# Two causal attentions of a hybrid network: smaller head groups, projections inside the ring of score fills, normalisation with tokens on the partitions

### Which function is being tuned?

```python
x = x + _L0_attn_a_ref(_layernorm(x), wq, wk, wv, wo)   # 32 heads of 16, 8 kv heads
...
x = x + _L1_attn_a_ref(_layernorm(x), wq, wk, wv, wo)   # 32 heads of 16, 1 kv head
...
q = (x @ wq).reshape(b, s, NH, HD)
k = (x @ wk).reshape(b, s, NKV, HD)
v = (x @ wv).reshape(b, s, NKV, HD)
scores = jnp.einsum("bihd,bjhd->bhij", q, k) * SCALE
scores = jnp.where(causal, scores, min)
attn = jax.nn.softmax(scores, axis=-1)
out = jnp.einsum("bhij,bjhd->bihd", attn, v)
return out.reshape(b, s, NH * HD) @ wo
```

### Which lines change?

Groups have 8 heads instead of 16, so there are 8 of them and each has 22 fills. The projections take their PSUM banks from the ring of fills; K and Q of batch 0 come first, and the last four projections stand at units 2, 10, 18 and 26 of the loop. Each projection is written to DRAM per part and read back at once, with its own semaphores, and the first fill waits for one K and the eight heads of Q that it needs. Fills and nmt of later groups are spread over the loop, six units ahead. The three parts of the maxima are made on GpSimd. The products and denominators are copied out by ScalarE, transposed on TensorE so that tokens lie on partitions ("tq"), normalised there by VectorE with a reciprocal of 128 x 16 and a multiplication, and transposed back ("tb"). The output weights and the FFN weights are loaded behind the sixth projection.

```diff
-        split_q = {s: nc.dram_tensor(f"split_q{s}", [3, DIM, TOK], BF16, kind="Internal").ap() for s in KV}
-        split_k = {s: nc.dram_tensor(f"split_k{s}", [3, KV[s] * HD, TOK], BF16, kind="Internal").ap() for s in KV}
+            am[s].update(spl_out=[sem(f"spl_out{s}{i}") for i in range(2)], back_k=[sem(f"back_k{s}{b}") for b in range(BATCH)],
+                         back_q=[[sem(f"back_q{s}{b}{mm}") for mm in range(KC)] for b in range(BATCH)],
+                         mt_in=[sem(f"mt_in{s}{i}") for i in range(2)])
+        split_q = {s: nc.dram_tensor(f"split_q{s}", [HEADS, 3, HD, TOK], BF16, kind="Internal").ap() for s in KV}
+        split_k = {s: nc.dram_tensor(f"split_k{s}", [KV[s], 6, HD, TOK], BF16, kind="Internal").ap() for s in KV}
+        Q_ROWS = ((0, 3), (48, 2), (80, 1))
+        K_COPIES = ((0, 1, 2), (3, 4), (5,))
...
-        o_raw = at(35840, 2048).rearrange("p (r n) -> p r n", r=4)
-        den = at(2048, 1024).rearrange("p (r n) -> p r n", r=2)
+        o_raw = at(35840, 1024).rearrange("p (r n) -> p r n", r=2)
+        On = at(36864, 1024).rearrange("p (r q n) -> p r q n", r=2, q=NTB)
...
+        GH = 8
+        GROUPS = BATCH * HEADS // GH
...
+        NF = len(FILLS)
+        PROJ = [("k", 0, 0)] + [("q", m, 0) for m in range(KC)] + [("k", 0, 1)] + [("q", m, 1) for m in range(KC)]
+        NPJ = len(PROJ)
+        PER = GH // 4 * 8
+        UNITS = GROUPS * PER
+        LEAD = 6
+        LATE = {2: 6, 10: 7, 18: 8, 26: 9}
+        OUT_AT = {80: 0, 90: 1, 100: 2, 110: 3}
 
...
+            steps = [("proj", 0), ("proj", 1), ("proj", 2), ("v", 0), ("proj", 3)]
+            ahead = [("fill", g, f) if f < NF else ("nmt", g) for g in range(GROUPS) for f in range(NF + 1)]
+            steps += ahead[:8] + [("proj", 4)] + ahead[8:16] + [("proj", 5)] + ahead[16:NF + 1] + [("v", 1)]
+            done = NF + 1
+            for u in range(UNITS):
+                want = min(len(ahead), NF + 1 + -(-(u + LEAD) * (NF + 1) // PER))
+                steps.append(("st", u))
+                if u % 2 and u >= 3:
+                    v = (u - 3) // 2
+                    steps.append(("pv", v))
+                    if v >= 5 and v % 4 == 1:
+                        steps.append(("tq", v // 4 - 1))
+                    if v >= 11 and v % 8 == 3:
+                        steps.append(("tb", v // 8 - 1))
+                if u in LATE:
+                    steps.append(("proj", LATE[u]))
+                steps += ahead[done:want]
+                done = max(done, want)
+                if u in OUT_AT:
+                    steps.append(("out", OUT_AT[u]))
+            c = UNITS // 16 - 1
+            steps += [("pv", UNITS // 2 - 1), ("early", NTB), ("tq", 2 * c + 1), ("early", NTB + 1), ("tb", c)]
+            steps += [("early", NTB + 2), ("early", NTB + 3), ("next", 0)]
             steps += [("out", NTB + t) for t in range(NTB)]
             return steps
...
-        RING = [x for x in STEPS if x[0] in ("fill", "nmt", "out")]
+        RING = [x for x in STEPS if x[0] in ("proj", "fill", "nmt", "tq", "tb", "out")]
...
+        def split_writes(i):
+
+            return 6 if PROJ[i][0] == "k" else 3
+
+        def split_written(i):
+
+            return DMA * sum(split_writes(j) for j in range(i % 2, i + 1, 2))
+
+        def attention_sp(sp, s, later):
             m, kv = am[s], KV[s]
             for step in STEPS:
                 if step[0] == "proj":
                     i = step[1]
                     kind, mm, b = PROJ[i]
                     rows = kv * HD if kind == "k" else P
+                    tok = slice(b * SEQ, b * SEQ + SEQ)
+                    for level, made in enumerate((m["hi"], m["mid"], m["lo"])):
+                        sp.wait_ge(made, i + 1)
+                        for c in K_COPIES[level] if kind == "k" else (level,):
+                            dst = split_k[s][:, c, :, tok] if kind == "k" else split_q[s][HPC * mm:HPC * mm + HPC, c, :, tok]
+                            sp.dma_start(dst, spl[0:rows, i % 2, level, :]).then_inc(m["spl_out"][i % 2], DMA)
+                    sp.wait_ge(m["spl_out"][i % 2], split_written(i))
+                    if kind == "k":
+                        sp.dma_start(K6[0:96, 0:kv, tok], split_k[s][:, :, :, tok].rearrange("g c d n -> (c d) g n")
+                                     ).then_inc(m["back_k"][b], DMA)
+                    else:
+                        if i == 2:
+                            sp.wait_ge(xt_ready, NT * s + NT)
+                        for row, copies in Q_ROWS:
+                            src = split_q[s][HPC * mm:HPC * mm + HPC, 0:copies, :, tok].rearrange("h c d n -> (c d) h n")
+                            sp.dma_start(Q6[row:row + HD * copies, HPC * mm:HPC * mm + HPC, tok], src).then_inc(m["back_q"][b][mm], DMA)
+                    if i == 5:
+                        later()
...
-                    if i < LAG:
-                        transposes(pe, s, (NT - LAG + i,))
-                    pe.wait_ge(xt_ready, NT * s + (NTB if i == 0 else NT))
+                    a = ring_of(step)
+                    pe.wait_ge(xt_ready, NT * s + (NTB if i < 2 else NT))
                     w = a_wk_sb[:, :, 0:kv * HD] if kind == "k" else a_wq_sb[:, :, mm * P:mm * P + P]
-                    if i >= 4:
-                        pe.wait_ge(m["rest"], i - 3)
+                    if a >= NA:
+                        pe.wait_ge(m["ring"], a - NA + 1)
                     for k in range(KC):
-                        last = nc.tensor.matmul(PS[0:w.shape[2], 2 + (i + 2) % 4, :], w[:, k, :], XT[:, k, b * SEQ:b * SEQ + SEQ],
+                        last = nc.tensor.matmul(PS[0:w.shape[2], ABANKS[a % NA], :], w[:, k, :], XT[:, k, b * SEQ:b * SEQ + SEQ],
                                                 start=k == 0, stop=k == KC - 1)
-                    last.then_inc(m["prj_ps"], 1)
+                    last.then_inc(m["fill"], 1)
+                    if i < 2:
+                        transposes(pe, s, BEHIND[s][i])
...
+                        if g * GH % HEADS == 0:
+                            pe.wait_ge(m["back_k"][b], DMA)
+                        pe.wait_ge(m["back_q"][b][h0 // HPC], DMA * len(Q_ROWS))
+                    pe.wait_ge(m["ring"], a - NA + 1)
...
+                elif step[0] == "tq":
+
+                    i = step[1]
+                    a = ring_of(step)
+                    pe.wait_ge(m["ring"], a - NA + 1)
+                    pe.wait_ge(m["o_sb"], i + 1)
+                    for qt in range(NTB):
+                        last = nc.tensor.transpose(PS[:, ABANKS[a % NA], qt * P:qt * P + P], o_raw[:, i % 2, qt * P:qt * P + P], ident[:, :])
+                    last.then_inc(m["fill"], 1)
+                elif step[0] == "tb":
+
+                    c = step[1]
+                    a = ring_of(step)
+                    pe.wait_ge(m["ring"], max(a - NA, ring_of(("tq", 2 * c + 1))) + 1)
+                    for qt in range(NTB):
+                        last = nc.tensor.transpose(PS[:, ABANKS[a % NA], qt * P:qt * P + P], On[:, c % 2, qt, :], ident[:, :])
+                    last.then_inc(m["fill"], 1)
                 elif step[0] == "out":
                     t = step[1]
-                    if t < NTB:
-                        pe.wait_ge(m["ring"], ring_of(step) - NA + 1)
-                    pe.wait_ge(m["norm"], KC * (t // NTB + 1))
+                    a = ring_of(step)
+                    pe.wait_ge(m["ring"], max(a - NA if t < NTB else 0, ring_of(("tb", KC * (t // NTB + 1) - 1))) + 1)
+                    if t == 0:
+                        pe.wait_ge(m["wo"], DMA)
...
+                elif step[0] == "pv" and step[1] % 4 == 3:
+                    i = step[1] // 4
+                    act.wait_ge(m["pv"], step[1] + 1)
+                    if i >= 2:
+                        act.wait_ge(m["fill"], ring_of(("tq", i - 2)) + 1)
+                    nc.scalar.copy(o_raw[:, i % 2, :], PS[:, OB, :]).then_inc(m["o_sb"], 1)
...
+                elif step[0] == "tq":
+
+                    i = step[1]
+                    a = ring_of(step)
+                    dve.wait_ge(m["fill"], a + 1)
+                    o = PS[:, ABANKS[a % NA], :].rearrange("p (q j d) -> p q j d", q=NTB, j=4)
+                    own.done(nc.vector.reciprocal(rden[:, i % 2, :, :], o[:, :, :, HD]))
+                    nc.vector.tensor_tensor(On[:, i // 2 % 2, :, 64 * (i % 2):64 * (i % 2) + 64].rearrange("p q (j d) -> p q j d", j=4), o[:, :, :, 0:HD],
+                                            rden[:, i % 2, :, :].unsqueeze(3).broadcast_to([P, NTB, 4, HD]), ALU.mult
+                                            ).then_inc(m["ring"], 1)
+                elif step[0] == "tb":
+
+                    c = step[1]
+                    a = ring_of(step)
+                    b = c // KC
+                    dve.wait_ge(m["fill"], a + 1)
+                    if c == 1:
+                        for i in (NPJ - 2, NPJ - 1):
```

(174 more changed lines are left out.)

54 lines of the change are left out of this document (12 added, 42 removed).

### What does the profiler show before the change?

One profiled execution on the slowest core, in us unless ns is written; L12 is line 12 of the kernel. 1 busy time (PEld: TensorE's weight loads), 2 busy tenths in 40 slices (PEclk: granted clock), 3 DMA queues, 4 the chain that ended last, 5 costly groups with the idle time before them and its releaser, 6 DMA issues.

```text
span 1657.6 us, 21126 instructions
## 1 busy us (share of the span) xinstructions
PE 1317.0 (79%) x8500; PEld 626.0 (38%) x8500; DVE 1134.0 (68%) x1376; ACT 503.3 (30%) x808; POOL 636.9 (38%) x444
## 2 busy tenths in 40 slices
PE   7699999994576677984667678799899998978558
PEld 3345444431222222431222223435455444435444
DVE  3468855477999999469999995643788655003743
ACT  2025553116333332035333331111255531111111
POOL 6110103203988784008978872322100025001203
PEclk9899999996799999986999999898999999988558
DMA  6751111215000000023000003108421112574101
GB/s 214 161 84 28 28 28 23 79 45 211 6 6 14 6 7 13 26 96 133 13 7 6 7 0 54 53 2 158 68 42 29 26 24 77 94 128 68 20 3 51
DMA packets 78305, 88.64 MB, mean 53 GB/s; under 512 B 15968, under 2 KB 59840, under 8 KB 76032
## 3 DMA queue, kind: packets, MB, share of 16 engines
q1 hardware_dynamic: 77440, 86.90, 22.5%
q0 software_dynamic: 768, 0.39, 0.1%
HBM read 62.79 MB, written 15.70 MB: 47 GB/s over the span
## 4 chain that ended last, share of the span: by engine, by line
DVE 40%; PE 38%; issue 11%; DMA 5%; ACT 2%; SPq 2%; POOL 2%; DVEq 0%; ACTq 0%; POOLq 0%
DVE arena L1057 10%; DVE nmf L458 5%; DVE Wg L1057 5%; DVE arena L1061 4%; PE PS L384 4%; PE PS L367 4%; PE PS L842 3%; PE PS L821 3%; PE PS L696 3%; PE PS L338 3%; PE PS L574 3%; PE PS L1169 2%; DVE Wg L1061 2%; PE PS L311 2%; DMA heads_qkv<-arena 2%
## 5 line engine op out<-in xcount | busy, mean ns | idle before, releaser
L977 POOL TENSOR_TENSOR arena<-arena 128x1024 f32<-128x1024 f32 x84 | 252.9, 3031 | 46.2 <-PE PS L872 44.0
L938 ACT ACTIVATE PS<-arena 128x511 f32<-128x511 f32 x256 | 166.1, 681 | 304.5 <-DVE arena L1057 192.4
L872 PE MATMUL PS<-arena,ident 128*128 128x512 f32 x336 | 181.0, 666 | 91.9 <-DVE arena L1061 90.6
L458 DVE TENSOR_REDUCE nmf<-PS 128x1 f32<-128x384 f32 (+3 forms) x352 | 199.8, 633 | 33.6 <-PE PS L340 33.5
L439 ACT ACTIVATE arena<-PS 128x1024 f32<-128x1024 f32 (+3 forms) x256 | 174.6, 703 | 150.1 <-PE PS L369 149.7
L1057 DVE TENSOR_TENSOR_SCAN arena<-PS,arena 128x1024 f32<-128x1024 f32 x84 | 190.5, 2276 | 0.0
L872 PE MATMUL PS<-Wg,ident 128*128 128x512 f32 x176 | 96.7, 676 | 90.4 <-DVE Wg L1061 89.8
L338 PE MATMUL PS<-arena 96*128 96x384 bf16 (+3 forms) x512 | 131.3, 313 | 25.3 <-DMA arena<-split_q 13.5
L977 POOL TENSOR_TENSOR Wg<-arena 128x1024 f32<-128x1024 f32 x44 | 133.4, 3047 | 20.6 <-PE PS L872 20.3
L872 PEld LDWEIGHTS PS<-arena,ident 128*128 128x128 f32 x336 | 62.8, 204 | 201.9 <-DVE arena L1061 149.5
L367 PE MATMUL PS<-arena 99*128 99x256 bf16 (+3 forms) x512 | 124.1, 301 | 4.2 <-ACT arena L439 4.1
(11 more groups left out here) (167 smaller groups left out, 2053.8 us busy)
## 6 DMA issues: line engine op xcount, KB each, us to landing
arena<-bc_dram SPq DMA_DIRECT2D x16, 1024.0 KB, 11.9
arena<-split_q SPq DMA_DIRECT2D x96, 128.0 KB, 5.7
arena<-arena SPq DMA_DIRECT2D x256, 32.0 KB, 2.0
arena<-in_m_win SPq DMA_DIRECT2D x32, 256.0 KB, 2.7
split_q<-arena SPq DMA_DIRECT2D x16, 384.0 KB, 4.9
heads_qkv<-arena SPq DMA_DIRECT2D x24, 256.0 KB, 2.9
arena<-heads_qkv SPq DMA_DIRECT2D x12, 512.0 KB, 9.9
X<-in_x SPq DMA_DIRECT2D x4, 512.0 KB, 5.3
```

The costliest lines, as they stand in the source:

```text
L458: red = nc.vector.tensor_reduce(nmf[:, qt, h:h + n], PS[:, ABANKS[a % NA], 0:n * (qt + 1) * P].rearrange("p (h n) -> p h n", h=n), AX.X, A ...
L872: last = nc.tensor.matmul(PS[:, 4 + k % 2, :], ident[:, :], chunk_buffer(q)[:, e, :], start=False, stop=c == NCH - 1 and e == 1)
L938: last = nc.scalar.activation(PS[:, q % 2 * 2 + e, 1:SEQ], dt_[:, i, 1:SEQ], ACT.Exp, scale=Aneg[:, i, 2 * c + e:2 * c + e + 1])
L977: nc.gpsimd.tensor_tensor(chunk_buffer(q), dtu[:, k % 2, :].unsqueeze(1).broadcast_to([P, 2, SEQ]), Bbc[:, 2 * c:2 * c + 2, :], ALU.mult). ...
```

### How fast was the old version?

| | before |
|---|---|
| time, median of 3 runs | 1672.19 us (1667.94 to 1672.37) |
| span of the profiled execution | 1657.6 us |
| PE busy | 1317.0 us, 79% |
| DVE busy | 1134.0 us, 68% |
| ACT busy | 503.3 us, 30% |
| POOL busy | 636.9 us, 38% |
| PE busy in 60 to 90 us | 20.94 of 30 us, granted clock 0.82 |
| attention M: first transpose, first pv in the chain, first output tile added | 1107.46, 1189.72, 1362.13 us |

### What happened to the run time?

The kernel now needs 1.4% more time.

| | before | after |
|---|---|---|
| time, median of 4 runs each | 1670.71 us | 1691.68 us (1688.13 to 1695.87) |
| ratio after / before | | 1.0144 [1.0118, 1.0170] |
| span of the profiled execution | 1657.6 us | 1689.5 us |
| PE busy | 1317.0 us | 1345.6 us |
| PE not busy (span less busy) | 340.6 us | 343.9 us |

The change made the kernel 21 to 24 us slower: 21.0 us by the two medians, which stand at 1.0126 to one another, and 24 us by the recorded ratio of 1.0144, taken of 1667.53 us, the median of before beside most of the experiments. The profiled execution of before is shorter than any of its four timed runs, so the two profiles stand 31.9 us apart: TensorE is busy 28.6 us longer and idle 3.3 us longer.

A forecast was written before the change was run, and what follows sets the result against it. It took a slow start (DRAM round trip, VectorE-paced fills), then a loop nearly filling TensorE and VectorE, as bounds. Per attention: -38 start, +34 loop, -7 tail, -3 weights, so -14, -28 for both: 1644 us, range 1616 to 1668.

The forecast's parts named there:

- The loop starts 35 to 40 us earlier: Ahead of each attention's loop: only one K and one Q projection back from DRAM and 22 fills needed; 35 to 40 us less.
- 3 us more for the output weights: Start of each attention: output weights no longer hold it up, a further 3 us saved.
- The loop grows by 34 us net: Loop over scores and values: added fills, projections, transposes and waits, less VectorE's relief, make it about 34 us longer.
- VectorE's relief: In the loop: reciprocals leave VectorE, ScalarE copies products and fills are spread evenly, so TensorE stops waiting; 20 us back.
- Waits at the maxima: In the loop: TensorE idles about 2 us at each maxima transposition in seven groups, 14 us in all.
- The transposes cost 18 us and VectorE's relief gives 20 back: In the loop: 96 added f32 transposes priced at 18.0 us, against 20 us of TensorE's waiting for VectorE removed.
- The price of 0.19 us each: In the loop: the price per f32 transpose behind 18.0 us for 96, taken from what as many cost before.
- fills are spread evenly: In the loop: even placement of fills, with less VectorE work, ends TensorE's waits for VectorE; part of the 20 us.
- The sign of the normalisation: In each attention's loop: transposes at 18 us against 20 us of relief, so the new normalisation comes out 2 us cheaper.
- The tail loses 7 us: Behind each attention's loop: small transfers and 3.4 us of reciprocals go away, 7 us less.
- The way to the other side: TensorE limits the loop, transposes and maxima waits cost in full; each attention ends 6 us later, 1684 us; slower: 0.08.
- nothing back: Part of the slower case, in the loop: the even order of fills gives back none of the 20 us.

### Why was the prediction wrong?

The forecast was 1644 us, 28 us faster; the kernel took 1691.68 us, ratio 1.0144 [1.0118, 1.0170] to before.

**The main cause of the slowing** is that TensorE now waits at the transposition of each group's maxima. There are twice as many groups, and each transposition stands one unit behind its group's last fill (a fill computes one bank of scores for the row maxima), with the four GpSimd instructions that split the maxima in between. The trace shows 27.0 us of these waits in the whole kernel, against 7.4 us before, and a granted clock of 0.50 after one of them. With the transpositions three fills later, fills 8 units ahead instead of 6 and the same work, the kernel took 1668.81 us, ratio 1.0013 [1.0000, 1.0026]: 23 us less, and the whole loss but 0.1% was gone. With fills 8 units ahead alone it took 1700.47 us, so it is the place that counts.

**The second cost** is the new normalisation: put alone into the kernel before, the kernel took 1681.33 us against 1667.53, 13.8 us more. The two costs come to about 37 us, and the kernel lost 21 to 24. The rest of the new order is therefore worth about 13 to 16 us if the parts add up, which was not run by itself.

Step by step, for each attention (the forecast's sum was -38 for the start, +34 for the loop, -7 for the tail and -3 for the weights; measured in the profiles: -22.9, +35.0 and about 0 in attention A, -17.0, +36.3 and about 0 in M, the weights within the start):

- *The loop starts 35 to 40 us earlier, and 3 us more for the output weights: the step that failed most.* It started 22.9 and 17.0 us earlier. The first fills did come 25 us earlier (about 41 us instead of 66), but 22 fills with two projections among them took 20 us, not 12. Then TensorE waited 4.8 us for GpSimd, which was filling rows of ones, the second half of V took 6.35 us at a granted clock of 0.58 (the first half 3.73 at 1.00), and one of the four late projections, 3.5 us, came ahead of the first product. From the last of the first fills to the first product it was 22.4 us, against 15.6 before. Of 22.9 us, 19.6 were TensorE work, most of which only went into the loop; TensorE's idle time ahead of the loop fell from 26.8 to 23.6 us. Over both attentions this step was some 42 us short, weights included.
- *The loop grows by 34 us net.* It grew by 35.0 and 36.3 us. The sum was right, partly by luck, since its terms were wrong in both directions. The loop took in three projections, not four (10.9 us, not 15), and the transposes and VectorE's relief were both too large, as the next point tells. Waits at the maxima were put at 14 us; the trace has 9.8 us of them in attention A's loop, and the run without most of them ended that loop 12.1 us earlier, of which 9.5 were idle time and 2.6 busy time at the lower clock. That term was right.
- *The transposes cost 18 us and VectorE's relief gives 20 back.* Both were too large. Three of four transposes left out saved 7 us of the whole kernel, about 0.05 us each; but the first of a set costs more, and whole sets, put alone into the kernel before, added 9.2 us of busy time in attention A's loop for 80 transposes in the record, so about 11 us for 96, an estimate. The price of 0.19 us each was the mean busy time over sets that mostly stood alone, while in a full loop their ends overlap the next work. The relief was 2.5 us, in a loop of before in which TensorE already was busy 152.85 of 159.4 us: at most 6.6 us of idle time could come back. That fills are spread evenly was not run by itself. The sign of the normalisation came out wrong: about 7 us dearer in each attention, not 2 cheaper.
- *The tail loses 7 us.* It lost nothing: from the end of the last product to the first output tile 13.1 us before and 13.2 after. The small transfers and reciprocals had run beside the early output products, which keep TensorE busy by themselves (12.56 of 13.1 us in attention M before, 13.30 of 13.30 after). The chain of before named the transfers; the busy column beside it shows that taking them away leaves the products.
- *The way to the other side* was named as TensorE being the limit with the waits in full, at 1684 us. Its limit, its waits and its "nothing back" were the right mechanism, with too small a chance (0.08), and the range ended at 1668. That its number lies only 8 us off is luck: it kept 38 us for the start, 7 for the tail and the full price of the transposes, and these errors partly cancel.

The Trainium skill, "TensorE: Matmul & The Clock Gate", section "What's actually happening", says that the array's clock is gated to half speed unless the engine has lately been busy. The trace of the kernel after agrees as to the level: 1.00 before the wait at 145 us, 0.50 (1.2 of 2.4 GHz) behind it. It was not so behind every wait: after the one at 169 us the clock stayed at 1.00.

### What carries over to other kernels?

Where an engine is 96% busy in a loop, as TensorE was here, work taken out of a slow start and put into the loop is moved, not saved: price a new order by the idle time that it takes away, stretch by stretch, on the engine that limits. In an engine that runs in order, place an instruction that depends on a chain over other engines as many units behind its source as that chain lasts, and count again when groups get smaller, since each group brings one such wait. Before a stretch is counted as saved because transfers leave the chain, see what the limiting engine does meanwhile.

### What did the runs show of the hardware?

Waits of 2 us in a loop that is otherwise full sometimes brought TensorE to half clock. In the kernel after, the wait at 145 us was followed by 3 us at 0.50, and a product of eight matmuls of up to 512 columns took 1.80 us in place of 1.00; the wait of 1.95 us at 169 us was followed by 1.00. With 9.5 us less idle time up to the end of attention A's loop, the same number of matmuls took 2.6 us less. A f32 transpose of 128 x 128 in a set of four has a mean of 0.286 us in the record, but a whole set held TensorE for 0.49 us (168.46 to 168.95 us), and leaving out three of the four gained only 0.05 us each.
